# Attribute splitting in 17 chunks inside the loop, GIN nodes in three groups, and an earlier root product

### What does this kernel compute?

```python
h = silu(edge_attr @ W1 + b1)                        # 103125 x 8 -> x 64
We = (h @ W2 + b2).reshape(-1, 16, 16)
msg = einsum('ei,eio->eo', x[src], We)
aggr = segment_sum(msg, dst) / max(count(dst), 1)
x = layernorm(x + silu(layernorm(aggr + x @ root + bias) + x))
def gin(x, eps, wa, ba, wb, bb):
    h = (1 + eps) * x + segment_sum(x[src], dst)
    return relu(h @ wa + ba) @ wb + bb
h = relu(gin(x, eps1, w1a, b1a, w1b, b1b))
h = log_softmax(gin(h, eps2, w2a, b2a, w2b, b2b))
x = layernorm(x + h)
```

### What was edited?

The attributes are loaded, split and stored in 17 chunks of 384 elements a partition: one ahead of the loop, the others during it, by DVE alone, in the first three quarters of every third unit. `src_l` has one buffer instead of two, and its load comes after the `stack` load of the same step. The GIN nodes are handled in groups of 8, 8 and 9 blocks, the first two of which go through transposition and weights between apply products; the bias products come earlier. The root product stands at the end of the loop, with its constants loaded during the last unit. The first GIN layer starts from `node_x` and no longer waits for its copy in DRAM.

```diff
-EA_CHUNKS = 3
+EA_UNITS = 3
+EA_CHUNKS = UNITS // EA_UNITS
+GIN_GROUPS = [range(0, 8), range(8, 16), range(16, BLOCKS_C)]
...
-        src_l = [conv_sb(f"src_l{s}", [P, ONEHOT * P], f16) for s in range(2)]
+        src_l = conv_sb("src_l", [P, ONEHOT * P], f16)
+        ea_now = conv_sb("ea_now", [P, EA_N], f32)
...
                 def load_l(u):
-                    s = u % 2
-                    if u >= 2:
-                        sp.wait_ge(src_hots, u - 1)
-                    sp.dma_start(src_l[s][:, :], ...
+                    if u:
+                        sp.wait_ge(src_hots, u)
+                    sp.dma_start(src_l[:, :], ...
...
                 for g in range(2, GROUPS):
+                    if g % (2 * EA_UNITS) == 4 and g // (2 * EA_UNITS) + 1 < EA_CHUNKS:
+                        store_parts(g // (2 * EA_UNITS) + 1)
+                    load_stack(g)
                     if g % 2 == 0 and g // 2 + 1 < UNITS:
                         load_l(g // 2 + 1)
-                    load_stack(g)
...
+            def root_now():
+                pe.wait_ge(node_constants_in, 16 * NODE_CONSTANTS)
+                pe.wait_ge(picks, 2 * UNITS)
+                for j in range(4):
+                    pe.matmul(bank[:, 4, P * j:P * j + P], x_node_cols[:, j, :], mat["root"], start=True, stop=False)
...
+                root_now()
                 pe.wait_ge(counts_kept, QUARTERS)
                 group_values(UNITS - 1)
...
             def dense_gin(g, wa, wb, bias_row):
-                pe.wait_ge(nodes_ready, g + 1)
+                if g:
+                    pe.wait_ge(nodes_ready, g)
+                else:
+                    pe.wait_ge(x1_made, 1)
...
+                gather_to(3)
                 for j in range(4):
-                    mm = pe.transpose(bank[:, 7, ...
...
+                    pe.matmul(bank[:, 1, P * j:P * j + P], one_row[:, :], bias_row, start=(j == 0), stop=False, skip_group_check=True)
+                turn(0)
+                for b in range(3 * BLOCKS_A_BANK + 5, SLOT_BLOCKS):
+                    apply(b)
+                first_weights(0)
+                turn(1)
+                second_weights(0)
+                first_weights(1)
+                gather_to(APPLY_BANKS)
+                second_weights(1)
+                turn(2)
+                first_weights(2)
+                second_weights(2)
...
+            def split_attributes(c, steps):
+                for m in steps:
+                    if m == 0:
+                        dve.wait_ge(ea_in, 16 * (c + 1))
+                        if c:
+                            dve.wait_ge(ea_stored, 16 * SPLITS * c)
+                    else:
+                        dve.wait_ge(ea_rest[m - 1], c + 1)
+                    dve.tensor_copy(ea_part[m][:, :], ea_now[:, :]).then_inc(ea_split[m], 1)
+                    if m < SPLITS - 1:
+                        dve.wait_ge(ea_split[m], c + 1)
+                        dve.tensor_tensor(ea_now[:, :], ea_now[:, :], ea_part[m][:, :], ALU.subtract).then_inc(ea_rest[m], 1)
...
             def merged():
+                split_attributes(0, range(SPLITS))
                 build_table()
...
                         count_hots(Q)
+                        if u % EA_UNITS == 0 and q < SPLITS and u // EA_UNITS + 1 < EA_CHUNKS:
+                            split_attributes(u // EA_UNITS + 1, [q])
                         if q == 0:
                             tile_hots(u)
...
             def dense_gins():
-                dve.wait_ge(table_in, 16 * 2)
-                for k in range(2):
-                    ins = dve.tensor_scalar(one_eps[:, k:k + 1], ...
-                dve.memset(gin_in[:, :, :], 0.0)
-                dve.memset(node_h[:, :, :], 0.0).then_inc(nodes_ready, 1)
                 split_nodes(0)
```

More of the change, by code:

```diff
@@ L38 @@
 STACKED = TILES * P
-EA_CHUNKS = 3
-EA_N = EDGE_N * EDGE_F // P
+EA_UNITS = 3
+EA_CHUNKS = UNITS // EA_UNITS
+EA_E = EDGE_N // EA_CHUNKS
+EA_N = EA_E * EDGE_F // P
 K1 = HIDDEN + 1
@@ L57 @@
 APPLY_BANKS = -(-SLOT_BLOCKS // BLOCKS_A_BANK)
+GIN_GROUPS = [range(0, 8), range(8, 16), range(16, BLOCKS_C)]
+GIN_COLS = [[0], [1], [2, 3]]
+TURN_BANK = [7, 4, 7]
+MID_BANK = [0, 2, 0]
 S2 = 4
@@ L74, in reached_by_slots, with group_of @@
     return reached(P * first, P * (last + 1), SLOT)
+def group_of(c):
+    return next(k for k, blocks in enumerate(GIN_GROUPS) if c in blocks)
 REACHED = [reached_by_slots(b) for b in range(SLOT_BLOCKS)]
@@ L82 @@
 assert GUARDS * GUARD == BLOCKS_C * SLOTS and QUARTER == BY_SIGN and H == 1 << H_BITS and P == 1 << P_BITS and SPLITS * REST <= P and UNIT * TILE_SLOTS == P
-assert max(len(r) for r in REACHED + CONV_REACHED) * P <= LP and EA_N % EA_CHUNKS == 0 and STACKED <= EA_N // EA_CHUNKS
+assert max(len(r) for r in REACHED + CONV_REACHED) * P <= LP and UNITS == EA_UNITS * EA_CHUNKS and EA_E % STACKED == 0
 def gnn_kernel(nc, x_rows, x_cols, x_nodes, ids, src_all, dst_all, src_rows, tile_bases, side_bases, conv_bases, conv_offsets, dense_bases,
@@ L112, in gnn_kernel @@
         guard_row = nc.dram_tensor("guard_row", (BLOCKS_C, SLOTS), f8, kind="Internal").ap()
-        ea_parts = nc.dram_tensor("ea_parts", (SPLITS, EDGE_F, EDGE_N), bf16, kind="Internal").ap()
+        ea_parts = nc.dram_tensor("ea_parts", (EA_CHUNKS, SPLITS, EDGE_F, EA_E), bf16, kind="Internal").ap()
         under, early = scope()
-        ea_flat = early("ea_flat", [P, EA_N], f32)
         dst_all_sb = early("dst_all_sb", [P, TILE_N], i32)
@@ L139, in gnn_kernel @@
         is_local = early("is_local", [1, 1], i32)
[L141 to L144, removed]
         general, general_sb = scope()
@@ L215, in gnn_kernel @@
         table_rest = conv_sb("table_rest", [P, P], bf16)
-        src_l = [conv_sb(f"src_l{s}", [P, ONEHOT * P], f16) for s in range(2)]
+        src_l = conv_sb("src_l", [P, ONEHOT * P], f16)
+        ea_now = conv_sb("ea_now", [P, EA_N], f32)
+        ea_part = [conv_sb(f"ea_part{k}", [P, EA_N], bf16) for k in range(SPLITS)]
         src_hot = [conv_sb(f"src_hot{s}", [P, WHOLE + 1, ONEHOT * P], bf16) for s in range(2)]
@@ L234, in gnn_kernel @@
         conv.close()
+        mats_sb = sb("mats_sb", [P, len(MATS), P], f32)
+        row_vecs_sb = sb("row_vecs_sb", [P, len(ROWS), H, F], f32)
+        ident_sb = sb("ident_sb", [P, P], f32)
+        diff_sb = sb("diff_sb", [P, P], f32)
+        x_node = sb("x_node", [P, BLOCKS_C, F], f32)
+        x_node_cols = sb("x_node_cols", [P, 4, P], f32)
         slot_to_node = sb("slot_to_node", [P, len(REACH_AT), P], f8)
@@ L260, in gnn_kernel @@
         one_eps = sb("one_eps", [P, 2], f32)
-        diff_sb = sb("diff_sb", [P, P], f32)
+        gin_cols = sb("gin_cols", [P, 4 * P], f32)
+        gin_mid = sb("gin_mid", [P, 4 * P], f32)
+        guard = sb("guard", [GUARDS, GUARD], f8)
         over = sb("over", [GUARDS, GUARD], bf16)
@@ L288, in gnn_kernel @@
         x_node_zeroed = sem("x_node_zeroed")
-        ea_in = [sem(f"ea_in{k}") for k in range(EA_CHUNKS)]
+        ea_in = sem("ea_in")
         x_row_zeroed = sem("x_row_zeroed")
@@ L305, in gnn_kernel @@
         ea_rest = [sem(f"ea_rest{n}") for n in range(SPLITS - 1)]
-        ea_stored = [sem(f"ea_stored{k}") for k in range(EA_CHUNKS)]
+        ea_stored = sem("ea_stored")
         stack_in = [sem(f"stack_in{s}") for s in range(2)]
@@ L460, in _, with load_attributes @@
             sp.dma_start(src_rows_sb[:, :], src_rows).then_inc(rows_in, 16)
+            def load_attributes(c):
+                sp.dma_start(ea_now[:, :], edge_attr_flat[:, EA_N * c:EA_N * c + EA_N]).then_inc(ea_in, 16)
+            load_attributes(0)
             sp.wait_ge(x_row_zeroed, 1)
@@ L467, in _ @@
                 sp.dma_start(dst, src).then_inc(consts_in, 16)
-            n = EA_N // EA_CHUNKS
-            for k in range(EA_CHUNKS):
-                sp.dma_start(ea_flat[:, n * k:n * k + n], edge_attr_flat[:, n * k:n * k + n]).then_inc(ea_in[k], 16)
             late = [(w2_now[:, :, :], w2_flat), (fold_sb[:, :], fold), (vecs_sb[:, :], vecs)]
@@ L488, in load_l @@
                 def load_l(u):
-                    s = u % 2
-                    if u >= 2:
-                        sp.wait_ge(src_hots, u - 1)
-                    sp.dma_start(src_l[s][:, :], l_rows[u:u + 1, BY_DMA * P:].to_broadcast([P, ONEHOT * P])).then_inc(l_in[s], 16)
+                    if u:
+                        sp.wait_ge(src_hots, u)
+                    sp.dma_start(src_l[:, :], l_rows[u:u + 1, BY_DMA * P:].to_broadcast([P, ONEHOT * P])).then_inc(l_in[u % 2], 16)
                 def load_stack(g):
-                    s = g % 2
+                    s, c = g % 2, STACKED * g // EA_E
@@ L496, in load_stack @@
+                    at = STACKED * g - EA_E * c
                     if g >= 2:
                         sp.wait_ge(hid_made, 2 * (g - 1))
-                    chunks = {(STACKED * g) % EA_N // n, (STACKED * g + STACKED - 1) % EA_N // n}
-                    for k in sorted(chunks):
```

(166 more changed lines are left out.)

25 lines of the change are left out of this document (1 added, 24 removed).

### What did one profiled run look like?

One profiled execution on the slowest core, in us unless ns is written; L12 is line 12 of the kernel. 1 busy time (PEld: TensorE's weight loads), 2 busy tenths in 40 slices (PEclk: granted clock), 3 DMA queues, 4 the chain that ended last, 5 costly groups with the idle time before them and its releaser, 6 DMA issues.

```text
span 790.0 us, 32294 instructions
## 1 busy us (share of the span) xinstructions
PE 657.1 (83%) x13121; PEld 580.1 (73%) x13121; DVE 556.7 (70%) x1802; ACT 560.7 (71%) x1557; POOL 418.7 (53%) x412
## 2 busy tenths in 40 slices
PE   0028999999999999999999999999999984596972
PEld 0027888888888888888888888888888852493962
DVE  5857877877787778777877787778777777633233
ACT  0357999999999999999999999999999931000002
POOL 0884676766676767677776776777766000000000
PEclk9968999999999999999999999999999955696885
DMA  8533222222222222222222222222222030000000
GB/s 284 181 128 82 61 54 54 66 59 56 53 65 59 56 54 64 59 58 51 65 58 60 51 65 58 60 50 66 57 63 46 26 76 2 13 5 1 3 3 12
DMA packets 46367, 47.10 MB, mean 60 GB/s; under 512 B 22194, under 2 KB 29617, under 8 KB 45831
## 3 DMA queue, kind: packets, MB, share of 16 engines
q1 hardware_dynamic: 33159, 41.60, 18.3%
q0 software_dynamic: 13056, 3.37, 5.1%
HBM read 39.17 MB, written 5.74 MB: 57 GB/s over the span
## 4 chain that ended last, share of the span: by engine, by line
PE 40%; ACT 39%; DVE 11%; issue 8%; DMA 1%; SPq 1%; ACTq 0%; DVEq 0%
PE bank L713 14%; ACT dense_src L998 14%; ACT adjacency L977 9%; ACT z_sb L989 8%; PE bank L882 7%; PE bank L769 7%; ACT hid_now L967 5%; PE bank L760 5%; PE bank L729 2%; ACT groups_sb L1003 2%; PE bank L715 2%; DVE conv_to_node L1310 1%; ACT ea_part L961 1%; DVE ea_left L1186 1%; PE bank L902 1%
## 5 line engine op out<-in xcount | busy, mean ns | idle before, releaser
L616 POOL DMA_INDIRECT x_src<-in_x_rows,src_all_sb x408 | 418.5, 1026 | 189.7 <-issue 128.4
L998 ACT ACTIVATE dense_src<-iota_all,sign_bias 128x128 bf16<-128x128 f16 x816 | 263.4, 418 | 1.5 <-issue 1.5
L713 PE MATMUL bank<-table_parts,src_hot 128*128 128x128 bf16 x3672 | 244.2, 221 | 15.2 <-DVE picked L1216 14.7
L713 PEld LDWEIGHTS bank<-table_parts,src_hot 128*128 128x128 bf16 x3672 | 222.1, 99 | 22.3 <-issue 15.5
L977 ACT ACTIVATE adjacency<-bank 128x600 fp8e4<-128x600 f32 x204 | 145.9, 715 | 47.8 <-PE bank L769 46.1
L1216 DVE TENSOR_TENSOR picked<-bank,mask 128x512 f32<-128x512 f32 x102 | 70.5, 691 | 121.5 <-issue 78.5
L1230 DVE TENSOR_SCALAR dense_key<-iota_all,tile_key 128x150 bf16<-128x150 f16 x816 | 155.4, 261 | 0.0
L760 PE MATMUL bank<-x_slot,hid_now 64*65 64x64 f32 x3264 | 141.8, 226 | 15.9 <-ACT z_sb L989 11.0
L760 PEld LDWEIGHTS bank<-x_slot,hid_now 64*65 64x65 f32 x3264 | 116.7, 136 | 30.7 <-issue 25.4
L989 ACT ACTIVATE z_sb<-bank 65x512 f32<-65x512 f32 x204 | 124.5, 610 | 0.7 <-PE bank L760 0.7
L1198 DVE TENSOR_SCALAR src_hot<-src_l,columns_sb 128x1024 bf16<-128x1024 f16 x204 | 92.0, 493 | 0.0
(11 more groups left out here) (170 smaller groups left out, 453.7 us busy)
## 6 DMA issues: line engine op xcount, KB each, us to landing
stack<-ea_parts SPq DMA_DIRECT2D x306, 48.0 KB
src_l<-l_rows SPq DMA_DIRECT2D x51, 256.0 KB
x_src<-in_x_rows,src_all_sb POOLq DMA_INDIRECT x408
ea_parts<-ea_part SPq DMA_DIRECT2D x9, 544.0 KB, 2.9
ea_flat<-in_edge_attr_flat SPq DMA_DIRECT2D x3, 1088.0 KB, 10.8
dst_all_sb<-in_dst_all SPq DMA_DIRECT2D x1, 408.0 KB, 3.2
tile_bases_sb<-in_tile_bases SPq DMA_DIRECT2D x1, 408.0 KB, 4.7
src_low<-in_side_bases SPq DMA_DIRECT2D x2, 204.0 KB, 5.0
```

Of the source, the lines that this page charges most:

```text
L616: pool.indirect_dma_start(out=x_src[b][:, t, :], out_offset=None, in_=table_x, in_offset=bass.IndirectOffsetOnAxis(ap=src_all_sb[:, UNIT * ...
L713: pe.matmul(gathered_ps(t), src_hot[u % 2][:, c, at:at + P], table_parts[:, c, k, :], start=(c == 0 and k == 0), stop=False, skip_group_ch ...
L998: ins = act.activation(dense_src[Q % AHEAD][:, t, :], iota_l[:, 0:P], ACT.Sign, bias=sign_bias[:, tile:tile + 1])
```

### How fast was the old version?

| what | us |
|---|---|
| median time | 792.63 |
| profiled execution, its own time | 791.92 |
| its span in the trace | 790.0 |
| PE / ACT / DVE / GpSimd busy in the span | 657.1 / 560.7 / 556.7 / 418.7 |
| 80 to 620 us (loop): PE / DVE / ACT busy of 540 | 516.7 / 422.8 / 495.7 |
| DVE idle before `picked` in 80 to 620 us | 112.3 |
| root product in the tail, 654.66 to 660.46 | 5.8 |
| store of one part of one attribute chunk (544 KB), issue to landing, median | 2.9 |
| `ea_left`, a subtraction of 2176 elements a partition | 2.4 |

### What was predicted before the run?

The prediction took start, loop and tail to set the sum, with PE 96% busy in the loop. Gains of 32.5 us led to 760 us; the loop's 13 us loss made it 773 us, between 757 and 789.

### Did it help?

Run time went up by 0.56%.

The changed kernel takes 796.61 us (six runs, 795.8 to 798.83) against 792.54 us before (791.01 to 793.62): a ratio of 1.0056, 95% interval 1.004 to 1.0073. It is about half a per cent slower. The profiled execution took 796.58 us, its span is 794.8 us. Behind the small difference stand large ones that nearly cancel. The chain of waits, which before went through PE with 40% and ACT with 39%, now goes through PE, DVE and DMA.

A forecast was written before the change was run, and what follows sets the result against it.

The forecast's parts named there:

- Start: Before the first pick: one small chunk ahead of the loop shrinks the gap and brings one-hots earlier; 19 us gained.
- Tail: After the loop: node_x copy and memsets go, about 5.5 us; GIN groups done earlier save 7 us over two layers.
- Root product: Leaves the tail but stands ahead of the last group product, which DVE waits for; 1 us gained.
- Loop: In 51 units: 0.2 us each for the late row load, 0.3 us for splits, less overlap; 13 us lost.
- The other way: Late source row delays every loop unit by 0.8 us, 41 us in all, ending at 801 us; slower given 0.07.

### Why was the prediction wrong?

The forecast was 773 us, clearly faster; measured were 796.61 us, a ratio of 1.0056 to before. The main cause of the measured outcome is the place of one line in the SyncE queue: the load of the next source row stands behind the load of the attribute stack, whose wait for the hidden layer holds it back until VectorE already needs the row. With that order alone put back, still with one row buffer and all 16 splits of attribute chunks in the loop, the kernel takes 754.4 us, a ratio of 0.9534 to before; with the second row buffer put back and the order left as in the change it takes 798.23 us, 1.0094. So the order costs some 42 us, and the single buffer nothing that these runs show.

Point by point:

- *Start: 19 us gained by splitting one small chunk ahead of the loop.* Right. The first pick, where VectorE takes the gathered source features out of PSUM, moved from 56.65 to 36.17 us, 20.5 us.
- *Tail: 5.5 us for the copy of node_x, 7 us for the GIN groups.* Right in mechanism, and low: the copy gave 5.9 us, the two layers 5.0 and 5.9. From the last slot sum to the output the first layer now takes 8.1 us (729.47 to 737.58), where the forecast put 11 for 14.7; some of that is paid back in a longer stretch ahead of it.
- *Root product: 1 us gained.* Wrong in sign, and small. The stage that now holds it, last source gather to spreading of the unit sums, grew by 4.9 us: the eight small products run at a granted clock of 0.50 (the lower level, 1.2 GHz), 5.9 us in front of the last unit's value product, which VectorE waits for. Out of the stage behind it 2.8 us went. Net it cost 2 us, by the traces; it was not tried by itself.
- *Loop: 13 us lost, as 0.2 us a unit for the late row and 0.3 us for the splits, 25.5 us in 51 units, about halved for overlap.* This is the step that failed: the mechanism was named, its size was not. The loop lost 40.5 us (570.2 to 610.7 us from the first pick to the last gather). The forecast's own working had the row 2.9 us late and the idle time taking half of that; 1.4 us a unit was left, and 0.2 was charged without a reason. The runs put the late row alone, with no split, at some 17 us (773.68 against 756.37 with the row early), 0.3 us a unit; the splits at nothing while the row is early, but at 23 us, 0.45 a unit, once it is late. The two did not overlap, each made the other dearer, so there was nothing to halve.
- *The other way: the late row costs 0.8 us in every unit, 41 us in all, to 801 us.* Near in total, by luck: the loss came unevenly, and over half of it only with the splits. By the distances of the row loads a unit with a split was some 1.8 us longer (13.0 against 11.26), one without 0.4 (11.6).

What the sum missed is that the late row and the splits draw on the same idle time. VectorE had 0.8 to 0.9 us idle before one pick of a unit and 1.55 before the other, 2.4 in all, and a split unit needs 2.2. The sum took the late row's delay off the 1.55 us and charged the splits as if most of both was left. The runs show each alone and both:

| row load | splits in the loop | time, us | ratio to before |
|---|---|---|---|
| ahead of the stack load (one buffer) | ahead of `x_slot` | 754.4 | 0.9534 |
| behind it | none | 773.68 | 0.9785 |
| behind it | in the wait for the row | 770.5 | 0.973 |
| behind it (the change) | ahead of `x_slot` | 796.61 | 1.0056 |

With the row early the splits fit into the idle time: the loop takes 568.8 us with all of them, 570.2 before the change without any. (The changed kernel with the row early and no splits was not run; the loop of before stands in for it.) With the row late, VectorE starts the pick without idle time, each part of a split ahead of `x_slot` (the slotted source features, an operand of TensorE's) pushes it past the moment TensorE wants it, and TensorE stands still. In one such unit it stood still for 1.27 us, until 411.95 us, and then ran slower. The changed kernel's busy time by windows (us, busy of PE, PEld, DVE, ACT and POOL with counts, then PEclk, the granted clock as a share, DMA share, GB/s):

```profile
407.00:411.00 4.00, 3.67 (x79) 3.04 (x76) 3.86 (x14) 3.08 (x10) 3.09 (x4) 1.00 0.18 33
411.00:413.00 2.00, 1.05 (x18) 0.94 (x19) 2.00 (x8) 1.75 (x7) 1.67 (x2) 0.79 0.72 141
413.00:416.00 3.00, 3.00 (x34) 3.00 (x33) 2.38 (x9) 1.73 (x5) 0.95 (x1) 0.57 0.15 27
416.00:419.00 3.00, 2.75 (x58) 2.38 (x55) 2.33 (x6) 2.15 (x6) 2.25 (x3) 1.00 0.23 52
```

The mean granted clock falls from 1.00 (2.4 GHz) to 0.79 and 0.57 after the pause and is back at 1.00 from 416. In the chain a run of nine gather products took 1.07, 0.96 and 0.76 us there instead of 0.50 to 0.61, about 1.2 us more in three. Pause and slow clock together are 2.5 us, as much as this unit was longer. So the clock about doubled the price of this wait, which the forecast did not count. Not every wait: in 80 to 600 us TensorE stood still 19 times for 0.9 us or more, and ten times the clock then fell, for some 4 us; after a pause of 1.25 us, until 448.49, it stayed at 1.00. Without the splits it fell once in 12 such pauses, with the row early never. Over the same stretch the mean was 0.97 with the change and 1.00 in the kernel with the order put back. What the slow stretches cost shows in TensorE's busy time for the same products (busy us, share of the span, instructions), of the changed kernel, of the one without splits and of the one with the order put back:

```profile
PE 662.8 (83%) x13129; PEld 591.8 (74%) x13129; DVE 577.1 (73%) x1880; ACT 546.3 (69%) x1555; POOL 402.3 (51%) x412
PE 648.2 (84%) x13127; PEld 580.5 (75%) x13129; DVE 545.4 (70%) x1800; ACT 544.3 (70%) x1555; POOL 405.8 (52%) x412
PE 647.5 (86%) x13129; PEld 574.6 (77%) x13129; DVE 574.3 (77%) x1880; ACT 543.1 (72%) x1555; POOL 409.4 (55%) x412
```

By this estimate some 15 of the 42 us that the order cost are slower products, and the rest is TensorE standing still. Of what the splits add while the row is late, 20.7 us between the two spans (794.8 and 774.1), most is the slower products (14.6).

That the splits' amount of work was the cost, or their transfers, was excluded: moved behind `x_slot` into the wait for the row, the same work and the same transfers took 770.5 us instead of 796.61. What is left open is why some pauses are followed by a lower clock and others, as long, are not; and why, with the late row and no split, some units are 11.3 and others 12 to 14 us apart; the traces name the wait for the row in both.

### What carries over to other kernels?

A queue that issues transfers in program order makes each of them as late as the waits in front of it: moving a load behind another one's wait must be costed from when that wait ends, here a signal of the hidden layer. In the kernel before, the load went out at 398.65 us; behind the next stack load it would have been about 404.8, some 6 us later, and from issue to use the changed kernel took another 3.3 us. Idle time of an engine can be spent once: when two parts of a change both lean on the same 2.4 us a unit, add them first and then subtract. And where the engine that falls behind feeds TensorE, a pause can also lower its clock. Here that followed about half of the pauses of 0.9 us or more in the changed kernel, and where it did it cost about the pause again; so give such a pause a price between once and twice its length.

### What did the runs show of the hardware?

The Trainium skill, "DMA: Bandwidth & Descriptors", in the section "Anatomy of one DMA — SWDGE (gpsimd) path", says that DMA engines do not wait on semaphores, and that any such wait happens on the issuing sequencer before dispatch. That section is about the GpSimd path; the traces here agree for the SyncE queue, whose issuing waited 368.9 us in 80 to 620 us for the hidden layer's products ahead of the stack loads. With the row's load behind the stack load in order, it was issued 0.05 us after that one (400.56 + 1.10 to 401.71) with two buffers and 0.04 us after it (397.87 + 1.10 to 399.01) with one; ahead of it, it was issued 4.1 us before it.

TensorE's granted clock fell from 1.00 (2.4 GHz) to 0.79 and 0.57 after a pause of 1.27 us in the loop, which ended at 411.95 us, and was back at 1.00 from 416. The length of the pause alone does not say whether that happens: after 1.25 us, until 448.49 us in the same run, and after 2.16 us in the kernel without splits, the clock stayed at 1.00.
